# A routing spread over slots: one block from the lightning attention to the first experts

## The chip, the cores and the metric

The kernel runs on one core of one Trainium2 chip. The metric is the device time of one execution in microseconds (us). Of the kernel before, three timed runs are given: 1049.76, 1051.56 and 1060.0 us, so the median is 1051.56 us.

## The reference: what is computed

The input x has 4 batches of 512 tokens of 256 features. Four layers follow, each of them added to x after a layer norm:

```python
x = x + attn_a(layernorm(x))   # "lightning": chunked linear attention with decay, 16 heads
x = x + ffn(layernorm(x))      # experts, first time
x = x + attn_b(layernorm(x))   # softmax attention, 16 query heads, 4 key/value heads
x = x + ffn(layernorm(x))      # experts, second time
```

The ffn has 32 experts. A token's logits are softmaxed, its 8 largest kept, cut where their renormalised sum has reached 0.8 (here at most 7 remain), and the output is the weighted sum over the experts kept of `silu(g) * u @ w_d.T`, with `g, u = split(x @ w_gu.T)`, inner width 96.

## The kernel before, in words

All of x stays in SBUF as X, 16 tiles of 128 tokens, four per batch. The stages are `lightning` (L139), `experts` with the name f (L1363), `attention` (L1635, buffers b_), and `experts` with the name g. `program` (L2235) calls them. A stage writes one instruction stream for each engine inside a Block; leaving a Block drains every engine's queue and lines the engines up. Leaving a `signals` context (L62) clears its semaphores and lines them up again (L72). Before, lightning has a Block and `signals` of its own, and so do the first experts; attention and the second experts share one Block and the semaphores of the routing (`Shared`, L1356).

**Routing.** `Routing` (L898) works on one batch of 512 tokens at a time, in numbered steps. Steps 0 and 1 are the layer norm's statistics (on DVE, with a power on POOL), 2 scales the rows (DVE), 4 and 5 transpose their two halves (PE, ACT), 6 makes the logits (PE, ACT), 3 turns them (PE) and subtracts the largest (DVE), 7 is the exponential (ACT) and the 8 best (DVE), 8 to 10 choose, number and weigh the experts (DVE), 11 counts places (PE), and 12 (DVE) turns them into `index`, the DRAM rows to scatter to, and, for the last batch, into `pads`. Steps 13 to 16 (DVE) count tiles and write `tab`, the list of 128-row tiles that the experts read. POOL then scatters the batch's rows into DRAM, 28 indirect DMAs (L1010) per batch, the first of which waits for `index`.

**Experts.** 144 tiles of 128 rows go through in 72 pairs; the code calls a turn of the loop a slot. In slot u PE transposes pair u, does gate and up of pair u-1, transposes the hidden rows of u-2, and multiplies by `w_d` for u-3; ACT copies and does the silu; DVE "gates" pair u-1 (L1603, which releases PE's transpose of it one slot later). After these the engine does what `steps_at(u)` lists for the slot, in program order: an engine that waits in such a step holds up its own pairs behind it. SP loads the pairs, up to 8 ahead (L1442). Pairs 0 to 11 need the scatters of the first two batches, pairs 12 to 25 also those of the third and its list, pairs 26 to 71 those of the fourth, its list, and 32 stores of empty rows ("pads", L1451) that SP makes in groups of 4 behind its loads of pairs 11, 13, ... 25; the first group waits for `pads`.

POOL's order in the first experts is fixed: the power of step 1 of the last batch, the 24 scatters of the third batch that lightning has not done, the 28 of the last batch, then the results of pairs 0 to 60 (122 indirect DMAs, L1333). Results sit in a ring of 19 pairs until they are scattered.

**What decides which step stands in which slot** is a table written by hand, `together` (L2290). For f it puts steps 0 to 7 of the last batch all in slot 0, ahead of the first pair on every engine, 8 to 12 in slots 1 to 3, then the third batch's list (14, 15, 16 in slots 4 to 6), and the last batch's 13 to 16 in slots 7 to 10. Transposes of steps 4 and 5 write two PSUM banks, 1 and 7 (`bank_route`, L1401); pairs use bank 7 for results too.

Of the kernel before, what the change touches and what calls it, by code (L numbers as in the profile page):

```python
# [25 lines left out]
B, N, D = 4, 512, 256  # L26
TT = N // P
NT = B * TT
# [32 lines left out]
@contextmanager  # L61
def signals(nc):  # L62

    given = []

    def sem(name):
        given.append(nc.alloc_semaphore(name))
        return given[-1]

    yield sem  # L70
    nc.clear_and_free_semaphores(given)
    nc.all_engine_barrier()  # L72
# [63 lines left out]
    return last  # L136


def lightning(nc, X, ident, ps, d, area, routing, xs_dram, tables_loaded, first_loads, x_loaded, load_down):  # L139

# [15 lines left out]
    WITH_POWER = 3  # L158
    IN_DRAIN = 4
    with ExitStack() as ctx:  # L160
        signal = ctx.enter_context(signals(nc))

        def sb(n, shape, dt=F32):
            return ctx.enter_context(nc.sbuf_tensor(f"a_{n}", shape, dt))

# [6 lines left out]
        def weight(n, shape):  # L172
# [73 lines left out]
        consts = [(w_g2, d["Wg2"]), (norm_w, d["norm_w"]), (ld_heads, d["ld_heads"]), (ld_rows, d["ld_rows"]),  # L246
                  (gap, d["gap"]), (causal, d["causal"]), (ahead, d["ahead"]), (left, d["left"]),
                  (head_rows, d["head_rows"]), (diagonal, d["diagonal"])]
        block = ctx.enter_context(nc.Block())

        def some(count):

# [399 lines left out]
        def _(dve):  # L652
# [141 lines left out]
            for u in range(UNITS, UNITS + DRAIN):  # L794
                finish(u // QUADS, u % QUADS, B - 1)
                route(UNITS * (B - 1) + u)


class Norm:
# [556 lines left out]
class Shared:  # L1356


    def __init__(self, block, signal, finished, count):
        self.body, self.sem, self.finished, self.count = block, signal, finished, count  # L1360


def experts(nc, ident, ps, name, routing, w_gu, w_d, xs_dram, results, steps_at, scatters_at, results_at, loads_at,  # L1363
            adds_at, out_rows, wait_weights, shared=None):

# [11 lines left out]
    assert PADS_AT + PADS_EVERY * (E // PADS - 1) < (TILES - PHASES[-1][1]) // 2  # L1379
    LOADED = [COVERED[sum(t >= n for n in (2 * TT, 3 * TT, 3 * TT + TT // 2))] // 2 for t in range(NT)]  # L1380
    with ExitStack() as ctx:
        signal = shared.sem if shared else ctx.enter_context(signals(nc))

        def sb(n, shape, dt=F32):
            return ctx.enter_context(nc.sbuf_tensor(f"{name}_{n}", shape, dt))
# [12 lines left out]
        down_ready, y_ready, pads_stored = sem("down_ready"), sem("y_ready"), sem("pads_stored")  # L1398
        out_stored = sem("out_stored")
        bank_x, bank_gu, bank_h, bank_y = (0, 2), (3, 4), 5, (6, 7)  # L1400
        bank_route = [ps[:, 1, :], ps[:, 7, :], ps[:, 1, :], ps[:, 1, :]]  # L1401
        starts = [sum(tiles for _, tiles in PHASES[:n]) // 2 for n in range(len(PHASES))]
        assert nc.sbuf_base <= RESULTS_AT
        block = shared.body if shared else ctx.enter_context(nc.Block())

        def wait_before(eng):

            if shared:
                eng.wait_ge(shared.finished, shared.count)

        def place(u):

# [67 lines left out]
        @block.tensor  # L1480
        def _(pe):
            def turn(u):
                pe.wait_ge(loaded[u % RING], 32 * (u // RING + 1))
                if u >= 2:
                    pe.wait_ge(xt_sb, u - 1)
                for j in range(2):
                    for k in range(KD):
                        o = (KD * j + k) * P
                        ins = nc.tensor.transpose(ps[:, bank_x[u % 2], o:o + P], xs[:, u % RING, j, k * P:(k + 1) * P],  # L1489
                                                  ident[:, :])  # L1490
                ins.then_inc(turned, 1)

            def gate_up(u):
                experts = experts_of(pe, mybir.EngineType.PE, u)
                pe.wait_ge(xt_sb, u + 1)
                if u >= 2:
                    pe.wait_ge(h_ready, u - 1)
                for j in range(2):
                    for k in range(KD):
                        o = (KD * j + k) * P  # L1500
                        ins = nc.tensor.matmul(ps[:, bank_gu[u % 2], j * GU:(j + 1) * GU], xts[:, u % 2, o:o + P],  # L1501
                                               w_gu[:, k, bass.ds(experts[j] * GU, GU)], start=(k == 0),
                                               stop=(k == KD - 1))
                ins.then_inc(gu_ready, 1)
                return experts

            def turn_hidden(u):
                pe.wait_ge(h_ready, u + 1)
                if u >= 1:
                    pe.wait_ge(ht_sb, u)  # L1510
                for j in range(2):
                    ins = nc.tensor.transpose(ps[:, bank_h, j * P:(j + 1) * P], h[:, u % 2, j, :], ident[:, :])  # L1512
                ins.then_inc(h_turned, 1)

            def down(u, experts):
                pe.wait_ge(ht_sb, u + 1)
                if u >= 2:
                    pe.wait_ge(y_ready, u - 1)
                for j in range(2):
                    ins = nc.tensor.matmul(ps[:, bank_y[u % 2], j * D:(j + 1) * D], hts[:, u % 2, j * P:(j + 1) * P],  # L1520
                                           w_d[:, bass.ds(experts[j] * D, D)], start=True, stop=True)
                ins.then_inc(down_ready, 1)

            held = {}
            wait_before(pe)
            wait_weights(pe)
            for step, f in steps_at(0):
                if not (shared and step == 11):
                    routing.tensor(pe, step, f, bank_route, apart=True)
            for u in range(PAIRS + FLUSH):  # L1530
                if u < PAIRS:
                    turn(u)
                if 0 <= u - 1 < PAIRS:
                    held[u - 1] = gate_up(u - 1)
                if 0 <= u - 2 < PAIRS:
                    turn_hidden(u - 2)
                if 0 <= u - 3 < PAIRS:
                    down(u - 3, held.pop(u - 3))
                if shared and u == 1:
                    routing.tensor(pe, 11, B - 1, bank_route, apart=True)  # L1540
                for step, f in steps_at(u) if u > 0 else ():
                    routing.tensor(pe, step, f, bank_route, apart=True)

        @block.scalar
        def _(act):
# [71 lines left out]
        @block.gpsimd  # L1617
        def _(pool):
            for u in range(PAIRS + FLUSH):
                now = list(scatters_at(u))  # L1620
                if shared and u == 0:
                    f, k = now.pop(0)
                    routing.scatter(pool, f, k, xs_dram)
                for step, f in steps_at(u):
                    routing.gpsimd(pool, step, f)
                for f, k in now:
                    routing.scatter(pool, f, k, xs_dram)
                for v in results_at(u):
                    pool.wait_ge(y_ready, v + 1)
                    results.scatter(pool, v)  # L1630
            if out_rows is None:
                results.wait_scattered(pool, PAIRS - LATER)
# [602 lines left out]
def program(nc, d, out):  # L2235
    x_rows = d["x"].rearrange("b (t p) n -> p (b t) n", p=P)
    out_rows = out.rearrange("b (t p) n -> p (b t) n", p=P)
    with ExitStack() as ctx:
# [5 lines left out]
        X = sb("X", [P, NT, D])  # L2244
# [28 lines left out]
        def load_down(sp, use):  # L2273
            sp.dma_start(w_d[use][:, :], d["Wdown"]).then_inc(down_loaded[use], 16)

        def first_loads(sp, part):
# [5 lines left out]
            for dst, src in loads:  # L2282
# [4 lines left out]
            sp.dma_start(xs_dram[DUMMY:STORED, :].rearrange("(b p) n -> p b n", p=P),  # L2287
                         tables.pad_rows[:, None, :].broadcast_to([P, E, ROW])).then_inc(dummy_stored, 16)

        together = {"f": ((0, 1, 2, 4, 5, 6, 3, 7), (8,), (9, 11), (10, 12), (13,), (14,), (15,), (16,)),  # L2290
                    "g": ((0, 1, 2, 4, 5, 6, 3, 7, 8, 9, 11, 10, 12), (), (13,), (), (14,), (), (15,), (), (16,))}
        placed = {use: 1 + max(u for u, steps in enumerate(together[use]) if 12 in steps) for use in together}

        listed = ((14,), (15,), (16,))

        def steps_at(u, held):

            use = "f" if held else "g"
            if held and placed[use] <= u < placed[use] + len(listed):
                for step in listed[u - placed[use]]:  # L2300
                    yield step, B - 2
                return
            at = u - len(listed) if held and u >= placed[use] else u
            if at < len(together[use]):
                for step in together[use][at]:
                    yield step, B - 1

        def scatters_at(u, scattered, use):

# [46 lines left out]
        for use in ("f", "g"):  # L2356
            with signals(nc) as of_routing, ExitStack() as held:
# [3 lines left out]
                routing = Routing(nc, take, of_routing, f"{use}_route", X, ident, tables, rows, route_xt, tab, pads,  # L2361
                                  index)
                results = Results(nc, lambda n: signal(f"{use}_result_{n}"), X, ys, slots, parts, y_dram)
                shared = None
                if use == "f":
                    lightning(nc, X, ident, ps, d, area, routing, xs_dram, tables_loaded, first_loads, x_loaded,
                              lambda sp: load_down(sp, "f"))
                    scattered = 4
                else:
                    block = held.enter_context(nc.Block())  # L2370
                    finished, count = attention(nc, block, of_routing, X, ident, ps, d, area, turned_area, routing, xs_dram,
                                                held_results, lambda sp: load_down(sp, "g"))
                    shared = Shared(block, of_routing, finished, count)
                    scattered = 18
                final = use == "g"
                experts(nc, ident, ps, use, routing, w_gu, w_d[use], xs_dram, results,
                        lambda u: steps_at(u, not final),
                        lambda u: scatters_at(u, scattered, use), lambda u: results_at(u, scattered, final),
# [83 lines left out]
```

## Time and profile before

| | |
|---|---|
| median of three runs | 1051.56 us (1049.76 to 1060.0) |
| profiled execution, its own time | 1052.99 us |
| span of its trace | 1051.2 us |
| mean granted TensorE clock | 0.925 of full speed |
| busy: PE, DVE, ACT, POOL | 865.4, 580.3, 555.5, 622.1 us |

Lightning ends and the first experts begin at about 256 to 265 us of the span; the first experts end at about 494 us. In the rows further down a line of a timeline begins with its start and its duration; in brackets is how long the engine was idle before it, and what ended that. A name with q behind it (POOLq, SPq) is the engine's instruction queue, which runs ahead of the engine; DRAIN is the wait of a queue for its engine at the end of a block.

### The profile page before, as it was taken

How to read it: one execution, taken by the hardware profiler on the slowest of the kernel's cores; microseconds unless marked ns; L12 is line 12 of the kernel's file. 1: busy time of each engine (PE TensorE's matmuls, PEld its weight loads, DVE VectorE, ACT ScalarE, POOL GpSimd, SP SyncE). 2: the span in 40 equal slices, each digit the busy share in tenths (PEclk: the TensorE clock that was granted, in tenths of full speed). 3: DMA queues.
4: the chain of work that ended last, by engine and by line, in shares of the span. 5: the costliest groups of instructions: out<-in, count | busy, mean ns of one | idle time of the engine just before them, and what ended most of it. 6: DMA issues, size and time to landing. Idle time of an engine off the chain costs nothing.

```text
span 1051.2 us, 20616 instructions
## 1 busy us (share of the span) xinstructions
PE 865.4 (82%) x5512; PEld 654.0 (62%) x5512; DVE 580.3 (55%) x2104; ACT 555.5 (53%) x1124; POOL 622.1 (59%) x600
## 2 busy tenths in 40 slices
PE   5999989883689999997378897878765998999980
PEld 4566656652568899996343443534324998999870
DVE  4566786875563222226776578684646432322675
ACT  6333466651345555554267876685632564655540
POOL 2465548777677777775730010365575777777772
PEclk9999999986799999999569999998987999999995
DMA  9700002262679876674541011124436898767986
GB/s 347 261 1 1 1 31 83 91 240 94 225 254 306 278 246 219 216 242 146 172 140 36 36 36 36 51 88 175 170 130 203 288 296 271 239 219 219 346 273 205
DMA packets 93232, 181.64 MB, mean 173 GB/s; under 512 B 18986, under 2 KB 73789, under 8 KB 92737
## 3 DMA queue, kind: packets, MB, share of 16 engines
q1 hardware_dynamic: 68544, 114.19, 33.8%
q0 software_dynamic: 24576, 66.13, 17.1%
q8 instruction: 50, 0.82, 0.3%
q14 instruction: 62, 0.50, 0.2%
HBM read 96.34 MB, written 92.27 MB: 179 GB/s over the span
## 4 chain that ended last, share of the span: by engine, by line
PE 26%; DVE 10%; issue 7%; POOL 5%; DMA 3%; ACT 2%; DVEq 0%; SPq 0%; POOLq 0%; ACTq 0%
PE ps L1501 7%; PE ps L1520 5%; POOL expert_rows L1010 3%; DVE parts L1350 3%; PE ps L1872 3%; PE ps L1489 2%; PE ps L1860 2%; DMA parts<-result_rows 2%; PE ps L133 2%; PE ps L1512 1%; PE ps L1840 1%; POOL result_rows L1333 1%; DVE X L1353 1%; DVE b_work L2124 1%; DVE b_k_t L2149 1%
## 5 line engine op out<-in xcount | busy, mean ns | idle before, releaser
L1333 POOL DMA_INDIRECT result_rows<-ys,result_slots x288 | 288.0, 1000 | 88.0 <-issue 80.4
L1010 POOL DMA_INDIRECT expert_rows<-route_rows,index x224 | 221.3, 988 | 77.5 <-issue 71.5
L2011 ACT ACTIVATE b_probs<-ps 128x1024 f32<-128x1024 f32 x128 | 127.7, 1031 | 35.4 <-PE ps L1860 34.3
L1501 PE MATMUL ps<-w_gu,g_xts 128*128 x576 | 109.4, 334 | 0.1
L1501 PE MATMUL ps<-w_gu,f_xts 128*128 x576 | 106.7, 329 | 1.3 <-issue 1.3
L1501 PEld LDWEIGHTS ps<-w_gu,g_xts 128*128 128x128 f32 x576 | 95.2, 196 | 1.4 <-issue 1.3
L1501 PEld LDWEIGHTS ps<-w_gu,f_xts 128*128 128x128 f32 x576 | 92.5, 191 | 2.7 <-issue 2.7
L1872 PE MATMUL ps<-b_probs,b_v_pad 128*32 128x512 f32 x512 | 76.3, 671 | 12.9 <-issue 6.7
L1603 DVE SCALAR_TENSOR_TENSOR f_h<-ps,f_xs,f_gate 128x96 f32<-128x96 f32 x144 | 39.1, 313 | 84.3 <-ACT f_gate L1557 82.4
L1568 ACT COPY ys<-ps 128x512 f32<-128x512 f32 x144 | 83.6, 580 | 1.8 <-PE ps L1520 1.8
L1603 DVE SCALAR_TENSOR_TENSOR g_h<-ps,g_xs,g_gate 128x96 f32<-128x96 f32 x144 | 39.0, 313 | 81.1 <-ACT g_gate L1557 73.1
L401 PE MATMUL ps<-a_q_mask,a_k_t 128*128 128x512 f32 x128 | 67.8, 613 | 9.4 <-POOL a_q_mask L611 6.1
L1520 PE MATMUL ps<-g_w_d,g_hts 128*128 x288 | 74.7, 383 | 0.0
L1520 PE MATMUL ps<-f_w_d,f_hts 128*128 x288 | 74.2, 381 | 0.0
L1860 PE MATMUL ps<-b_q_t,b_k_t 64*128 64x512 f32 x256 | 61.9, 508 | 13.5 <-ACT b_probs L2011 11.0
L1350 DVE TENSOR_TENSOR parts<-parts 128x768 f32<-128x768 f32 (+2 forms) x96 | 66.3, 691 | 11.6 <-DMA parts<-result_rows 9.4
L1550 ACT COPY g_xts<-ps 128x512 f32<-128x512 f32 x72 | 42.1, 585 | 38.9 <-PE ps L1489 37.1
L1550 ACT COPY f_xts<-ps 128x512 f32<-128x512 f32 x72 | 42.1, 585 | 38.6 <-PE ps L1489 38.5
L682 DVE TENSOR_TENSOR a_weights<-ps,a_decay 128x512 f32<-128x512 f32 x64 | 44.0, 687 | 31.6 <-PE ps L401 31.1
L1860 PEld LDWEIGHTS ps<-b_q_t,b_k_t 64*128 64x128 f32 x256 | 24.6, 197 | 56.7 <-issue 27.7
L611 POOL TENSOR_TENSOR a_q_mask<-a_q_t,a_head_rows 128x512 f32<-128x512 f32 x36 | 37.4, 1049 | 33.4 <-PE ps L401 29.5
L619 POOL TENSOR_TENSOR a_rrms<-a_ms,a_root 128x16 f32<-128x16 f32 x16 | 47.7, 2982 | 12.1 <-DVE a_ms L746 12.0
(368 smaller groups left out, 1803.1 us busy)
## 6 DMA issues: line engine op xcount, KB each, us to landing
parts<-result_rows SPq DMA_DIRECT2D x32, 896.0 KB, 4.7
f_xs<-expert_rows SPq DMA_DIRECT2D x144, 160.0 KB
g_xs<-expert_rows SPq DMA_DIRECT2D x144, 160.0 KB, 2.9
expert_rows<-pad_rows SPq DMA_DIRECT2D x64, 160.0 KB
w_gu<-in_Wgu SPq DMA_DIRECT2D x1, 6144.0 KB, 18.6
expert_rows<-pad_rows SPq DMA_DIRECT2D x1, 5120.0 KB, 29.7
result_rows<-ys,result_slots POOLq DMA_INDIRECT x288, 3.1
f_w_d<-in_Wdown SPq DMA_DIRECT2D x1, 4096.0 KB, 14.8
```

The source lines that it names most:

```text
L401: nc.tensor.matmul(ps[:, bank_s + q % 2, :], k_t[:, q // 2, n * P:(n + 1) * P], q_mask[:, q % 2, :, :], start=True, stop=True).then_inc(sc ...
L1010: self.nc.gpsimd.indirect_dma_start(xs, bass.IndirectOffsetOnAxis(self.index[:, f, t, r:r + 1].bitcast(U32), 0), self.x_rows(f)[:, t, :], ...
L1333: self.nc.gpsimd.indirect_dma_start(self.y_dram, bass.IndirectOffsetOnAxis(self.slots[:, i, j:j + 1].bitcast(U32), 0), self.ys[:, i, j, :] ...
L1350: self.nc.vector.tensor_tensor(parts[:, 0:pairs, :], parts[:, 0:pairs, :], parts[:, left:left + pairs, :], ALU.add).then_inc(self.folded, 1)
L1501: ins = nc.tensor.matmul(ps[:, bank_gu[u % 2], j * GU:(j + 1) * GU], xts[:, u % 2, o:o + P], w_gu[:, k, bass.ds(experts[j] * GU, GU)], sta ...
L1520: ins = nc.tensor.matmul(ps[:, bank_y[u % 2], j * D:(j + 1) * D], hts[:, u % 2, j * P:(j + 1) * P], w_d[:, bass.ds(experts[j] * D, D)], st ...
L1550: nc.scalar.copy(xts[:, u % 2, :], ps[:, bank_x[u % 2], :]).then_inc(xt_sb, 1)
L1568: nc.scalar.copy(results.ys[:, results.at(u), :, :], ps[:, bank_y[u % 2], :].rearrange("p (j n) -> p j n", j=2)).then_inc(y_ready, 1)
L1603: ins = nc.vector.scalar_tensor_tensor(out=h[:, u % 2, j, 0:INTER], in0=up, scalar=share, in1=gate[:, u % 2, j, :], op0=ALU.mult, op1=ALU. ...
L1860: ins = nc.tensor.matmul(ps[:, 2 * (u % 2) + j, :], k_t[rows, g, st * P:(st + 1) * P], q_t[rows, 2 * g + jp, :], start=True, stop=True)
L1872: ins = nc.tensor.matmul(ps[j * PAD:(j + 1) * PAD, bank_values, :], v_pad[:, st, g, :], probs[:, (2 * i + j // 2) % RING, j % 2, :], start ...
L2011: nc.scalar.activation(probs[:, u % RING, :, :], ps[:, 2 * (u % 2):2 * (u % 2) + 2, :], ACT.Exp, scale=float(HD) ** -0.5).then_inc(exp_don ...
```

## The change

Lightning and the first experts come into one Block, with the semaphores of the routing. Each engine but POOL waits at the top of the experts for lightning's last addition to X (`wait_before`, 16 tiles added). The table for f gets one or two steps per slot: the last batch's steps 0 and 1 in slot 0, 2 and 4 in slot 1, 5 in slot 2, 6 in 3, 3 and 7 in 4, none in 5, 8 in 6, 9 and 11 in 7, 10 in 8, 12 in 9, 13 to 16 in 10 to 13. The third batch's list (14, 15, 16) moves to slots 2, 3 and 5. In f all routing uses PSUM bank 1, so step 5's transposes wait for ACT's copy of step 4's (`apart=False`). The second experts keep their table, banks and waits. When POOL starts the last batch's scatters in its order of instructions is unchanged (behind the third batch's 24).

```diff
-def lightning(nc, X, ident, ps, d, area, routing, xs_dram, ...):
+def lightning(nc, block, signal, X, ident, ps, d, area, routing, xs_dram, ...):
...
-        signal = ctx.enter_context(signals(nc))
...
-        block = ctx.enter_context(nc.Block())
...
+        return y_added, NT
...
-        signal = shared.sem if shared else ctx.enter_context(signals(nc))
+        signal = shared.sem
...
-        bank_route = [ps[:, 1, :], ps[:, 7, :], ps[:, 1, :], ps[:, 1, :]]
+        first_routed = shared.routed_first
+        bank_route = [ps[:, 1, :], ps[:, 7 if first_routed else 1, :], ps[:, 1, :], ps[:, 1, :]]
...
-        block = shared.body if shared else ctx.enter_context(nc.Block())
+        block = shared.body
...
-            if shared:
-                eng.wait_ge(shared.finished, shared.count)
+            eng.wait_ge(shared.finished, shared.count)
...
-                if not (shared and step == 11):
-                    routing.tensor(pe, step, f, bank_route, apart=True)
+                if not (shared.routed_first and step == 11):
+                    routing.tensor(pe, step, f, bank_route, apart=first_routed)
...
-        together = {"f": ((0, 1, 2, 4, 5, 6, 3, 7), (8,), (9, 11), (10, 12), (13,), (14,), (15,), (16,)),
+        together = {"f": ((0, 1), (2, 4), (5,), (6,), (3, 7), (), (8,), (9, 11), (10,), (12,), (13,), (14,), (15,), (16,)),
...
-        listed = ((14,), (15,), (16,))
+        listed = ((), (), (14,), (15,), (), (16,))
         def steps_at(u, held):
-            use = "f" if held else "g"
-            if held and placed[use] <= u < placed[use] + len(listed):
-                for step in listed[u - placed[use]]:
+            table = together["f" if held else "g"]
+            if u < len(table):
+                for step in table[u]:
+                    yield step, B - 1
+            if held and u < len(listed):
+                for step in listed[u]:
                     yield step, B - 2
-                return
-            at = u - len(listed) if held and u >= placed[use] else u
-            if at < len(together[use]):
-                for step in together[use][at]:
-                    yield step, B - 1
...
+                block = held.enter_context(nc.Block())
                 if use == "f":
-                    lightning(nc, X, ident, ps, d, area, routing, ...)
+                    finished, count = lightning(nc, block, of_routing, X, ident, ps, d, area, routing, ...)
...
+                shared = Shared(block, of_routing, finished, count, final)
```

## Rows read from the trace of the kernel before

**Rows 1.** Busy time by stretch: length, PE, PEld, DVE, ACT, POOL busy, PEclk, DMA, GB/s.

```profile
256.00:262.00 6.00, 0.01 (x1) 0.00 (x0) 0.42 (x1) 0.00 (x0) 3.73 (x4) 0.50 0.37 137
273.90:278.00 4.10, 4.10 (x21) 3.77 (x20) 2.09 (x11) 2.88 (x5) 3.19 (x4) 0.66 0.92 303
357.00:494.00 137.00, 135.15 (x852) 125.64 (x852) 48.25 (x204) 79.85 (x191) 102.52 (x105) 1.00 0.71 226
```

**Rows 2.** POOL in time: start, us, line, operation, count, idle before.

```profile
254.55 0.97 POOL L1010 DMA_INDIRECT expert_rows<-route_rows,index  x1 [0.30 <-issue]
259.67 0.97 POOL L1010 DMA_INDIRECT expert_rows<-route_rows,index  x1 [0.31 <-issue]
266.75 1.04 POOL L1002 TENSOR_TENSOR f_route_rstd<-f_route_var_eps,f_route_root 128x4 f32<-128x4 f32 x1 [6.10 <-DVE f_route_var_eps L1078]
297.65 0.97 POOL L1010 DMA_INDIRECT expert_rows<-route_rows,index  x1 [0.30 <-issue]
298.92 0.98 POOL L1010 DMA_INDIRECT expert_rows<-route_rows,index  x1 [0.30 <-issue]
...
490.28 0.97 POOL L1333 DMA_INDIRECT result_rows<-ys,result_slots  x1 [0.30 <-DMA result_rows<-ys,result_slots]
```

**Rows 3.** Queues at line 160, the lightning block's end: ns, start.

```profile
L160 POOLq DRAIN  x1: 8298/8298/8298, 255.2 to 255.2; - x1
```

**Rows 4.** DVE in time, the two instructions around that block end.

```profile
256.05 0.42 DVE L720 TENSOR_TENSOR X<-X,ps 128x256 f32<-128x256 f32 x1 [1.76 <-PE ps L133]
264.62 0.17 DVE L1608 MEMSET f_h<- 128x128 f32 x1 [8.15 <-PEq L72]
```

**Rows 5.** DVE in time, later: routing step 2, step 3, gatings, pads.

```profile
267.82 1.43 DVE L1086 TENSOR_SCALAR route_rows<-X,f_route_mean_var,f_route_rstd 128x256 f32<-128x256 f32 x4 [1.16 <-POOL f_route_rstd L1002]
274.10 0.29 DVE L1091 TENSOR_REDUCE f_route_top<-ps 128x4 f32<-128x128 f32 x1 [4.85 <-PE ps L1038]
278.26 0.54 DVE L1603 SCALAR_TENSOR_TENSOR f_h<-ps,f_xs,f_gate 128x96 f32<-128x96 f32 x2 [0.50 <-ACT f_gate L1557]
290.05 0.17 DVE L1184 TENSOR_SCALAR pads<-f_route_count 128x32 int32<-128x32 f32 x1
...
302.24 0.54 DVE L1603 SCALAR_TENSOR_TENSOR f_h<-ps,f_xs,f_gate 128x96 f32<-128x96 f32 x2
```

**Rows 6.** PE in time, first experts.

```profile
269.51 1.94 PE L1025 MATMUL ps<-ident,route_rows 128*128 128x128 f32 x8 [13.50 <-DVE route_rows L1086]
273.86 1.91 PE L1489 MATMUL ps<-ident,f_xs 128*128 128x128 f32 x8
282.98 1.56 PE L1501 MATMUL ps<-w_gu,f_xts 128*128 x8
...
357.84 0.66 PE L1489 MATMUL ps<-ident,f_xs 128*128 128x128 f32 x4 [1.24 <-DMA f_xs<-expert_rows]
```

**Rows 7.** ACT in time, its table load.

```profile
276.41 1.28 ACT L1557 ACT_TABLE_LOAD   x1
```

**Rows 8.** SP's queue in time, same stretch (merged issues).

```profile
265.57 27.64 SPq L1442 DMA_DIRECT2D f_xs<-expert_rows  x24
293.73 2.27 SPq L1451 DMA_DIRECT2D expert_rows<-pad_rows  x4
...
302.37 2.69 SPq L1442 DMA_DIRECT2D f_xs<-expert_rows  x4
354.46 110.17 SPq L1442 DMA_DIRECT2D f_xs<-expert_rows  x88
```

**Rows 9.** SP's waits, 256 to 520 us: total us, times, longest.

```profile
SPq L1438 <- DMA expert_rows<-pad_rows: 3.3, 1, 3.3
SPq L72 <- PEq L72: 1.6, 3, 0.7
```

**Rows 10.** End of the first experts: line 1381's queue, ns, start.

```profile
L1381 POOLq DRAIN  x1: 3487/3487/3487, 492.8 to 492.8; - x1
```

**Rows 11.** All engines in time, there: ACT's last copy.

```profile
493.47 0.59 ACT L1568 COPY ys<-ps 128x512 f32<-128x512 f32 x1 [0.33 <-PE ps L1520]
```

More of the change, by code:

```diff
@@ L136, in product, with lightning @@
     return last
-def lightning(nc, X, ident, ps, d, area, routing, xs_dram, tables_loaded, first_loads, x_loaded, load_down):
+def lightning(nc, block, signal, X, ident, ps, d, area, routing, xs_dram, tables_loaded, first_loads, x_loaded, load_down):
     HH = H // KD
@@ L1356, with __init__ @@
 class Shared:
-    def __init__(self, block, signal, finished, count):
-        self.body, self.sem, self.finished, self.count = block, signal, finished, count
+    def __init__(self, block, signal, finished, count, routed_first):
+        self.body, self.sem, self.finished, self.count, self.routed_first = block, signal, finished, count, routed_first
 def experts(nc, ident, ps, name, routing, w_gu, w_d, xs_dram, results, steps_at, scatters_at, results_at, loads_at,
-            adds_at, out_rows, wait_weights, shared=None):
+            adds_at, out_rows, wait_weights, shared):
     RING = 8
@@ L1538, in _ @@
                     down(u - 3, held.pop(u - 3))
-                if shared and u == 1:
+                if shared.routed_first and u == 1:
                     routing.tensor(pe, 11, B - 1, bank_route, apart=True)
                 for step, f in steps_at(u) if u > 0 else ():
-                    routing.tensor(pe, step, f, bank_route, apart=True)
+                    routing.tensor(pe, step, f, bank_route, apart=first_routed)
         @block.scalar
@@ L1620, in _ @@
                 now = list(scatters_at(u))
-                if shared and u == 0:
+                if shared.routed_first and u == 0:
                     f, k = now.pop(0)
@@ L2363, in program @@
                 results = Results(nc, lambda n: signal(f"{use}_result_{n}"), X, ys, slots, parts, y_dram)
-                shared = None
+                block = held.enter_context(nc.Block())
                 if use == "f":
-                    lightning(nc, X, ident, ps, d, area, routing, xs_dram, tables_loaded, first_loads, x_loaded,
-                              lambda sp: load_down(sp, "f"))
+                    finished, count = lightning(nc, block, of_routing, X, ident, ps, d, area, routing, xs_dram,
+                                                tables_loaded, first_loads, x_loaded, lambda sp: load_down(sp, "f"))
                     scattered = 4
                 else:
-                    block = held.enter_context(nc.Block())
                     finished, count = attention(nc, block, of_routing, X, ident, ps, d, area, turned_area, routing, xs_dram,
                                                 held_results, lambda sp: load_down(sp, "g"))
-                    shared = Shared(block, of_routing, finished, count)
                     scattered = 18
                 final = use == "g"
+                shared = Shared(block, of_routing, finished, count, final)
                 experts(nc, ident, ps, use, routing, w_gu, w_d[use], xs_dram, results,
```

## The prediction

> **What bounds the kernel now.** I read four views: busy time by stretch, for who is full where; each engine's own order of time across the seam from lightning to the first experts; the queues at the two block ends; and SP's waits.
>
> Between lightning's last work and the first pair nearly everything stands still: PE does nothing from 256 to 262 us [rows 1]. DVE adds the last tile to X at 256.05, done 256.47, and its next instruction is at 264.62 [rows 4]. The block's end does that: POOL's queue has to drain, from 255.2 for 8.3 us, so to 263.5 [rows 3], because POOL still works off four scatters of the third batch, the last at 259.67 [rows 2]. Then all of routing steps 0 to 7 run alone, PE's transposes at 269.51 and the first pair's only at 273.86 [rows 6].
>
> Once the pairs run, two engines are full: from 357 to 494 PE is busy 135.15 of 137 us [rows 1], and POOL issues indirect DMAs without a gap, from the last batch's first at 298.92 to the last result at 490.28 [rows 2]: 28 and 122 of them are 149 intervals of 1.284 us. The stage ends with POOL's queue: its drain from 492.8 lasts to 496.3 [rows 10], while ACT's last copy is done at 494.06 [rows 11]. So what the change is worth is read from one moment: **when POOL gets the last batch's index**. SP has a second moment tied to the same step, the pads, behind which the pairs from 26 on stand: PE waited there for the load at 357.84 [rows 6], after SP's wait of 3.3 us for stored pads [rows 9].
>
> **The change, part by part.**
>
> *Block end removed.* PE's first transposes need the first two batches' rows in DRAM and a load. The last of those scatters is issued at 254.55 [rows 2]; all scatters have landed by 263.5, 3.8 us after the last began, so this one has by 258.4 at the latest, and 256.47 is the earliest since SP waits for X. SP issues its first load 0.95 us after the barrier let go (265.57 less 264.62) [rows 4, 8], and a load takes 3.4 us to reach PE (354.46 to 357.84) [rows 6, 8]. Pair 0 turns between 260.8 and 262.7; I take 262.0, towards the late end, the drain being the only row that shows scatters finished. That is 11.9 us before the old 273.86.
>
> *POOL's head start.* With no drain it does the power of step 1 right behind its last lightning scatter, at 260.8; the statistics, first on DVE from 256.5, are ready by then. Before, the power was at 266.75 [rows 2]. From it to the last batch's first scatter took 32.2 us, the third batch's 24 scatters back to back, so POOL can take the last batch at 293.0, 5.9 us earlier, if the index is there.
>
> *Routing spread over slots.* DVE's order is: gate a pair, then the slot's steps, then gate the next. Before, from the gating of pair 0 at 278.26 to that of pair 6 at 302.24 DVE did steps 8, 9, 10 with 12, and 14, 15, 16, one slot each: 24.0 us, or 4.0 a slot [rows 5], where PE alone needs 2.9 (135.15 us for 852 matmuls [rows 1], 18 of them a pair). These instructions all stand ahead of the last batch's index now, since the third batch's list moved from behind step 12 to slots 2, 3 and 5, and 2, 3 and 7 come between pairs as well. In order:
>
> Pair 0 is gated 4.4 us after its turn, as before (273.86 to 278.26) [rows 5, 6]: 266.4. Slot 1: the gating 0.54, step 2 1.43 [rows 5], 0.26 to PE (267.82 plus 1.43, to 269.51), four transposes 0.97 (half of 1.94), pair 2's turn and pair 1's gate and up 0.66 and 1.56 [rows 6], silu and start of the gating 0.57 (from the table load's end, 277.69, to 278.26) [rows 5, 7]: 6.0, as PE must finish step 4 before it takes the next pair. Pair 1 is gated at 272.4. Slots 2, 3, 5, 6, 7, 8 and the 12 of slot 9 are the six old slots: 24.0. Slot 4, steps 3 and 7: before, from step 3's start to the next gating 4.16 [rows 5], with the old gating's 0.54 ahead 4.7, and one table load in it. The exponential between two silus now makes two; a load is 1.28 [rows 7], partly behind step 3; I take 5.2 between 4.7 and 6.0. Another gating, 0.5, ahead of step 12. **Index and pads: 266.4 + 6.0 + 24.0 + 5.2 + 0.5 = 302.1**, against 290.05 before [rows 5].
>
> The bounds: pair 0 at 260.8, slot 1 at the common 4.0, slot 4 at 4.7 give 298.4. Pair 0 at 262.7, slot 4 at 6.0, and PE at half clock through the next slots, where pairs 1 to 3 cost perhaps 1 us more each, give 306.6.
>
> *What is late next.* POOL, idle since 293.0, starts the last batch's scatters at 302.2 instead of 298.92: **3.3 us later**, for the rest of the stage, since the 150 DMAs behind it have no gap to make it good. SP has loaded pairs 0 to 11 and stands at the pads, with the loads of pair 12 and all later ones queued behind that wait. It stores pads from 302.6 for 2.27 and loads pair 12 from 305.4 (the gap of 0.5 as between 293.21 and 293.73), against 302.37 [rows 8]: 3.0 later, and so pair 26 and the rest, ACT's end at 497.1, still ahead of POOL's drain at 499.6. Pairs 0 to 11 turn earlier, which nobody needs: their results wait for POOL in the ring.
>
> *The rest.* One line-up of semaphores fewer at the experts' end: the three in the stretch cost SP 1.6 [rows 9], so 0.5 gained. The shared transposing bank makes step 5 wait for ACT's copy, but it stands a slot later, so nothing; without that slot it would cost PE the copy, under 1 us. DVE's waits of steps 8 and 12 for PE are covered by a pair as before. Attention and the second experts keep their tables and waits: nothing.
>
> **The sum:** 3.3 less 0.5, 2.8 us slower. On the profiled execution, 1052.99 (span 1051.2 and 1.8 around it), this gives 1055.8; that one stands 1.4 above the median, from which it would be 1054.4. I take 1055. The bounds of the index give -0.9 to +7.2, so 1050.5 to 1060.2.
>
> **The rivals.**
>
> *The head start gets through.* If the index is there by 293.0, POOL never stops: 5.9 and 0.5 gained, 1046 (1051.56 and 1052.99 less 6.4, rounded). It needs every slot ahead of step 12 to shrink to about 2.9 us. For it: PE alone can do that, and SP's and PE's idle stretch really goes. Against: six slots in a row took 4.0 with the same steps between the same pairs [rows 5]. The price of being between is linear: below 298.8 each us of index is a us gained.
>
> *The clock stays low.* It is 0.50 from 256 to 262 and still a mean 0.66 from 273.9 to 278, though PE was busy all of that [rows 1]; 0.50 is 1.2 GHz. The new order has PE wait for DVE in slots 1 to 8. At half clock a pair's 2.9 us become up to 5.7, more than DVE's 4.0, so 1.7 a slot; for six slots 10 more on the index: 1065. It decides if PE isn't at full clock by pair 3. Against: at half clock PE is itself the full engine, and before, the rise came in a stretch in which PE was kept busy without a break (4.10 of 4.10). The Trainium skill, TensorE: Matmul & The Clock Gate, Part 1, has it that the throttled state is the default and activity releases it. By that rule waits scattered among the pairs speak against this change; the trace agrees that the low clock came with the idle seam.
>
> *The merge doesn't bring the first pair forward as far.* If the first loads wait for everything in POOL's queue (263.5), pair 0 turns at 267.9, and the index comes 5.9 later: 1061. Against: the third batch's scatters have a semaphore of their own, which these loads don't wait for.
>
> **The numbers.** Chances: the forecast (index between 297.5 and 307) 0.67, the head start 0.13, the clock 0.11, the late first pair 0.09. One per cent, 10.5 us, is about what can be told from no change. A gain over 1% is beyond any case here, since POOL's head start is only 5.9: 0.02. Slower by over 1% needs the clock's case, at 1062 or above: 0.09. Within 1%: 0.89. The range reaches down into the head start, 1047, and up past the late pair, 1061.5.
>
> **What would show it.** Right: after the seam pair 0 turns near 262; POOL idle some 9 us before the last batch's first scatter, at 302; pads stored then; slots of 4 us; POOL's last result 3 us later than 490.28. Wrong: index before 298.8, or a wait of POOL for something else; PE at 0.5 beyond 275; the stage's end set by PE.

## The result, and the profile after

The changed kernel takes 1058.1 us (median of 20 runs), the kernel before 1051.38 (20 runs). Run against run the ratio is **1.0047, 95% interval 1.0032 to 1.0063**: about 5 us slower (the two medians by themselves lie 6.7 us apart), inside the one per cent that was called no change, and on the slower side as forecast. The profiled execution took 1057.97 us, 5.0 more than the one of before; its span is 1056.2.

Here is the changed kernel's order of time, from the seam to the start of the attention (start, duration, engine, line, what).

```profile
258.24 25.19 SPq L1441 DMA_DIRECT2D f_xs<-expert_rows  x24
...
260.65 1.04 POOL L1001 TENSOR_TENSOR f_route_rstd<-f_route_var_eps,f_route_root 128x4 f32<-128x4 f32 x1
...
261.63 1.09 PE L1488 MATMUL ps<-ident,f_xs 128*128 128x128 f32 x4 [5.64 <-DMA f_xs<-expert_rows]
...
264.06 1.12 PE L1488 MATMUL ps<-ident,f_xs 128*128 128x128 f32 x4 [1.34 <-DMA f_xs<-expert_rows]
...
264.97 2.90 PE L1500 MATMUL ps<-w_gu,f_xts 128*128 x8
...
268.39 0.54 DVE L1602 SCALAR_TENSOR_TENSOR f_h<-ps,f_xs,f_gate 128x96 f32<-128x96 f32 x2 [6.48 <-ACT f_gate L1556]
...
274.71 0.54 DVE L1602 SCALAR_TENSOR_TENSOR f_h<-ps,f_xs,f_gate 128x96 f32<-128x96 f32 x2 [4.19 <-ACT f_gate L1556]
...
281.04 0.54 DVE L1602 SCALAR_TENSOR_TENSOR f_h<-ps,f_xs,f_gate 128x96 f32<-128x96 f32 x2
...
281.28 1.28 ACT L1059 ACT_TABLE_LOAD   x1
...
285.37 0.54 DVE L1602 SCALAR_TENSOR_TENSOR f_h<-ps,f_xs,f_gate 128x96 f32<-128x96 f32 x2
...
291.37 0.97 POOL L1009 DMA_INDIRECT expert_rows<-route_rows,index  x1 [0.30 <-issue]
...
301.71 0.18 DVE L1179 TENSOR_SCALAR index<-f_route_cum 128x28 int32<-128x28 f32 x1
...
301.80 0.17 DVE L1183 TENSOR_SCALAR pads<-f_route_count 128x32 int32<-128x32 f32 x1
...
302.47 1.93 SPq L1450 DMA_DIRECT2D expert_rows<-pad_rows  x4
...
303.46 0.97 POOL L1009 DMA_INDIRECT expert_rows<-route_rows,index  x1 [11.12 <-issue]
...
305.56 2.54 SPq L1441 DMA_DIRECT2D f_xs<-expert_rows  x4
...
358.62 2.21 SPq L1441 DMA_DIRECT2D f_xs<-expert_rows  x2
...
363.02 0.66 PE L1488 MATMUL ps<-ident,f_xs 128*128 128x128 f32 x4 [0.90 <-DMA f_xs<-expert_rows]
...
495.44 0.97 POOL L1332 DMA_INDIRECT result_rows<-ys,result_slots  x1 [0.30 <-issue]
...
498.65 0.58 ACT L1567 COPY ys<-ps 128x512 f32<-128x512 f32 x1 [0.32 <-PE ps L1519]
...
503.30 0.09 DVE L985 MEMSET g_route_prob<- 128x32 f32 x1 [4.47 <-PEq L72]
```

The seam is gone: SP loads at 258.24 and PE turns pair 0 at 261.63, 12 us before the old 273.86 [rows 6]. POOL does the power at 260.65, and the 24th scatter of the third batch begins at 291.37. Then it stands still, because DVE writes the index only at 301.71 and the pads at 301.80, 12 us later than before [rows 5]. POOL resumes at 303.46 against 298.92, and its last result is issued at 495.44 against 490.28 [rows 2]. SP's loads of pairs from 26 on begin at 358.62 against 354.46 [rows 8], and PE turns pair 26 at 363.02 against 357.84 [rows 6].

SP's waits in the stage (total us, times, longest) show where the pads held it, and the wait for the one line-up of semaphores that is left, which alone cost SP 1.4 us where the three of before cost 1.6 [rows 9]:

```profile
SPq L1446 <- DVE pads L1183: 18.6, 1, 18.6
...
SPq L72 <- PEq L72: 1.4, 1, 1.4
```

POOL's queue drains at the end of the stage for the same 3.5 us as before [rows 10], from 498.0 and not 492.8 (two block ends on one line; the shortest and the first are this one's):

```profile
L2354 POOLq DRAIN  x2: 3497/9219/14941, 498.0 to 1028.9; - x2
```

The attention's first instruction in the kernel before, which answers to the one at 503.30, so 5.6 us earlier:

```profile
497.71 0.09 DVE L986 MEMSET g_route_prob<- 128x32 f32 x1 [4.07 <-PEq L72]
```

### The profile page after: what moved, and what is told of

Read it like the earlier page. It is cut to its first block, busy times and chain, and to the rows that moved or that the text cites. A ratio compares the mean times of both kernels' runs of the same rounds, so it can differ in the third digit from the quotient of the medians.

```text
span 1056.2 us, 20585 instructions
## 1 busy us (share of the span) xinstructions
PE 874.7 (83%) x5512; PEld 658.7 (62%) x5512; DVE 580.0 (55%) x2104; ACT 557.5 (53%) x1126; POOL 622.3 (59%) x600
## 4 chain that ended last, share of the span: by engine, by line
PE 23%; issue 9%; DVE 8%; POOL 6%; DMA 3%; ACT 1%; SPq 1%; DVEq 0%; POOLq 0%; ACTq 0%
PE ps L1500 7%; POOL expert_rows L1009 5%; PE ps L1519 4%; DVE parts L1349 3%; PE ps L1871 3%; PE ps L1488 2%; DMA parts<-result_rows 2%; PE ps L1859 2%; PE ps L133 2%; PE ps L1511 1%; PE ps L1839 1%; POOL result_rows L1332 1%; DVE X L1352 1%; ACT b_probs L2010 1%; DVE b_k_t L2148 1%
## 5 line engine op out<-in xcount | busy, mean ns | idle before, releaser
L1500 PE MATMUL ps<-w_gu,f_xts 128*128 x576 | 111.2, 338 | 3.0 <-issue 1.8
L1500 PEld LDWEIGHTS ps<-w_gu,f_xts 128*128 128x128 f32 x576 | 96.2, 198 | 5.2 <-issue 5.0
L1488 PE MATMUL ps<-ident,f_xs 128*128 128x128 f32 x288 | 46.0, 285 | 14.4 <-DMA f_xs<-expert_rows 14.4
## 6 DMA issues: line engine op xcount, KB each, us to landing
expert_rows<-pad_rows SPq DMA_DIRECT2D x1, 5120.0 KB, 29.7
```

## The experiments

Two readings were set against each other and against the merge of the blocks as such. By the first, the end of the stage follows POOL's first scatter of the last batch; by the second, it follows SP's pads and pair 26. In every fence below, the attention's first instruction (`g_route_prob`) stands for the end of the stage. The lines are each kernel's order of time, where nothing else is said.

**The merge alone.**

```diff
-together f: ((0, 1), (2, 4), (5,), (6,), (3, 7), (), (8,), (9, 11), (10,), (12,), ...)
+together f: ((0, 1, 2, 4, 5, 6, 3, 7), (8,), (9, 11), (10, 12), (13,), ...)
-listed = ((), (), (14,), (15,), (), (16,))
+listed = ((14,), (15,), (16,))   # from slot 4 on, as before; banks 1 and 7 as before
```

> One block and one set of semaphores as in the changed kernel, but the old table (steps 0 to 7 in slot 0), the old places of the third batch's list and the two old banks. Index theory (the stage ends a fixed time after POOL can start the last batch's scatters): the power of step 1 comes at 260.7 instead of 266.75, so the index at about 284, ahead of POOL, which then never stops; first scatter of the last batch at 292.7, last result at 484.3, attention begins near 492: 5.5 us faster than the kernel before, ratio 0.995. Rival, the merge itself costs (one stream, more semaphores cleared at once): not faster than before, ratio 1.000 or above.

Measured: 0.9956 (0.9927 to 0.9984), faster than before.

```profile
284.37 0.18 DVE L1183 TENSOR_SCALAR pads<-f_route_count 128x32 int32<-128x32 f32 x1
...
292.89 0.98 POOL L1009 DMA_INDIRECT expert_rows<-route_rows,index  x1 [0.30 <-issue]
...
491.98 0.09 DVE L985 MEMSET g_route_prob<- 128x32 f32 x1 [4.47 <-PEq L72]
```

Pads at 284.37, POOL's first scatter of the last batch at 292.89 without a pause ahead of it, attention at 491.98. The merge doesn't cost; it gives what POOL's head start was worth, 5.7 us at the attention's start (497.71 to 491.98), and the old table lets it through. By the ratios to the kernel before, this version beats both kernels.

**The table alone.**

```diff
 # the kernel before, two blocks
-together f, listed: as before
+together f, listed: as in the changed kernel; one bank, apart=False
```

> Two blocks as before, but the new table, the new places of the list and the one bank. Index theory: the first load again at 265.6, so pair 0 turns near 269, 7.3 us later than in the changed kernel, and everything behind it: index near 309, POOL's first scatter of the last batch near 310.8; ratio to before 1.0115, 12 us slower. Rival, the merge costs and the table is free: ratio 1.000.

Measured: 1.0107 (1.0064 to 1.015).

```profile
307.98 0.17 DVE L1184 TENSOR_SCALAR pads<-f_route_count 128x32 int32<-128x32 f32 x1
...
308.88 0.97 POOL L1010 DMA_INDIRECT expert_rows<-route_rows,index  x1 [10.05 <-DVE index L1180]
...
509.01 0.09 DVE L986 MEMSET g_route_prob<- 128x32 f32 x1 [1.82 <-PEq L72]
```

The table is the whole loss, and with the old seam ahead of it it costs 11 us: pads at 307.98, attention at 509.01. This edit holds the single bank too, which was not tried apart. In the changed kernel's trace it held nothing up: PE took step 5's transposes at 274.26, 2 us after ACT had copied step 4's (271.61, 0.58 us). The two parts add up to about the change, -0.44% and +1.07% against +0.47%.

**The list in DVE's idle time.**

```diff
-listed = ((), (), (14,), (15,), (), (16,))
+listed = ((14, 15, 16),)
```

> The changed kernel with the third batch's list (14, 15, 16) in slot 0, where DVE stands idle from 258.6 to 268.4 before the first pair. Slots 2, 3 and 5 took 3.6, 2.7 and 4.1 us from gating to gating; without the list each falls to PE's own pace of 2.8, so the index comes about 2 us earlier, at 299.8. Index theory: POOL's first scatter of the last batch 2 us earlier and the whole 2 us faster than the changed kernel, ratio to before 1.003. If DVE's work alone set the slots: 5.7 us, ratio 0.999. Rival, the index doesn't set the end: as the changed kernel, 1.005.

Measured: 1.0038 (1.0008 to 1.0068). By the ratio this can't be told from the changed kernel; the trace can tell.

```profile
273.72 0.54 DVE L1602 SCALAR_TENSOR_TENSOR f_h<-ps,f_xs,f_gate 128x96 f32<-128x96 f32 x2 [2.84 <-ACT f_gate L1556]
...
298.39 0.18 DVE L1183 TENSOR_SCALAR pads<-f_route_count 128x32 int32<-128x32 f32 x1
...
300.04 0.97 POOL L1009 DMA_INDIRECT expert_rows<-route_rows,index  x1 [7.26 <-issue]
...
500.13 0.09 DVE L985 MEMSET g_route_prob<- 128x32 f32 x1 [6.09 <-PEq L72]
```

Index and pads came 3.4 us earlier than in the changed kernel (pads 298.39 against 301.80), POOL's scatter 3.4 and the attention 3.2 earlier. But 1.0 of it was there already when pair 1 was gated (273.72 against 274.71), ahead of every slot that had held the list; PE's clock had risen earlier in this execution (see *Pair 0* below). The slots behind gave 2.4, near the 2 expected and well under the 5.7 of DVE's work.

**The pads later, POOL untouched.**

```diff
-PADS_AT, PADS_EVERY = 11, 2
+PADS_AT, PADS_EVERY = 17, 1    # first experts only
```

> The changed kernel, but in the first experts SP stores the pads behind the loads of pairs 17 to 24, a group each, and not behind 11, 13, ... 25. SP then doesn't stand before pair 12's load until the index is there (18.6 us in the changed kernel), and pair 26 can turn some 10 us earlier, near 350. POOL's work is the same. Index theory: no change against the changed kernel, ratio to before 1.005. Rival, the pads and SP set the end: the 5 us come back, ratio 1.000.

Measured: 1.0029 (1.0003 to 1.0055).

```profile
304.63 0.17 DVE L1183 TENSOR_SCALAR pads<-f_route_count 128x32 int32<-128x32 f32 x1
...
306.29 0.97 POOL L1009 DMA_INDIRECT expert_rows<-route_rows,index  x1 [13.25 <-issue]
...
348.42 26.87 SPq L1441 DMA_DIRECT2D f_xs<-expert_rows  x24
...
362.34 0.60 PE L1488 MATMUL ps<-ident,f_xs 128*128 128x128 f32 x4
...
497.27 0.59 ACT L1567 COPY ys<-ps 128x512 f32<-128x512 f32 x1 [0.32 <-PE ps L1519]
...
506.09 0.09 DVE L985 MEMSET g_route_prob<- 128x32 f32 x1 [8.63 <-PEq L72]
```

One of DVE's waits in the stage (total us, times, longest):

```profile
DVE result_slots L1593 <- DMA result_rows<-ys,result_slots: 17.7, 7, 11.0
```

SP's loads go on at 348.42 with pair 25 and at 350.24 with pair 26, 8.4 us earlier than in the changed kernel. Yet PE turned pair 26 only at 362.34, against 363.02, and not near 350 as expected. The ring was in the way: DVE waited 11.0 us ahead of pair 19, whose place in the ring of 19 pairs comes free when POOL has scattered the results of pair 0, and POOL does that behind the last batch's scatters. So the late index holds the pairs a second time, through POOL. The edit still tells the readings apart. Pair 26 was 0.7 us and ACT's last copy (497.27) 1.4 us earlier than in the changed kernel, but the attention came 2.8 later, with POOL: 199.8 us lie between POOL's first scatter of the last batch (306.29) and the attention (506.09), as 199.8 do in the changed kernel (303.46 to 503.30). In this execution the index itself came 2.8 later. The ratio excludes the 1.000 of the second reading only narrowly.

**Results ahead of the last batch, on POOL.**

```diff
 def early_pairs(scattered, use):
+    if use == "f":
+        return 4
```

> The changed kernel, but POOL scatters the results of pairs 0 to 3 (8 indirect DMAs, some 10.3 us) before the last batch's scatters, in the 11.1 us in which it waits for the index. The last batch's scatters then start where they did (303.5) and the 114 results left end 10 us earlier, at 485. Index theory with one bound only (POOL's queue from the index on): 10 us faster than the changed kernel, ratio to before 0.995. With a second bound behind it (SP's pads hold pair 26 to about 363, so ACT's last copy stays near 499.2): only some 2 us faster, attention begins near 501, ratio 1.003.

Measured: 1.0048 (1.002 to 1.0076): nothing gained.

```profile
301.59 0.97 POOL L1332 DMA_INDIRECT result_rows<-ys,result_slots  x1 [0.30 <-issue]
...
303.99 0.98 POOL L1009 DMA_INDIRECT expert_rows<-route_rows,index  x1 [1.43 <-DVE index L1179]
...
362.31 0.66 PE L1488 MATMUL ps<-ident,f_xs 128*128 128x128 f32 x4 [2.20 <-DMA f_xs<-expert_rows]
...
484.92 0.97 POOL L1332 DMA_INDIRECT result_rows<-ys,result_slots  x1 [0.30 <-issue]
...
499.32 0.59 ACT L1567 COPY ys<-ps 128x512 f32<-128x512 f32 x1 [0.28 <-PE ps L1519]
...
501.73 0.09 DVE L985 MEMSET g_route_prob<- 128x32 f32 x1 [2.23 <-PEq L72]
```

POOL's idle time is filled (its eighth result at 301.59, the last batch at 303.99) and its last result comes 10.5 us earlier, at 484.92. But PE turned pair 26 at 362.31, ACT's last copy is at 499.32 (363.02 and 498.65 in the changed kernel), and the attention begins at 501.73, only 1.6 earlier. So there is a second bound, the pads and pair 26, some 2 us behind the first.

**Both at once.**

```diff
+early_pairs: 4 for f
+PADS_AT, PADS_EVERY = 17, 1    # first experts only
```

> The changed kernel with both edits: pairs 0 to 3 scattered by POOL before the last batch, and the pads stored behind the loads of pairs 17 to 24. Both holds of the index on the end are loosened: POOL's last result near 485, pair 26 near 350 and ACT's last copy near 486 to 488. Index theory with two bounds: attention begins near 493, 10 us earlier than in the changed kernel, ratio to before 0.9955, about what the merge alone gives. If something else holds the end (results' ring, PE's clock): no better than the early results alone, 1.003.

Measured: 0.996 (0.9935 to 0.9986): by the two ratios 0.9% (9 us) faster than the changed kernel, faster than before, and level with the merge alone.

```profile
305.14 0.98 POOL L1009 DMA_INDIRECT expert_rows<-route_rows,index  x1 [1.96 <-DVE index L1179]
...
354.08 0.65 PE L1488 MATMUL ps<-ident,f_xs 128*128 128x128 f32 x4 [2.84 <-DMA f_xs<-expert_rows]
...
486.44 1.51 POOL L1332 DMA_INDIRECT result_rows<-ys,result_slots  x1 [0.30 <-issue]
...
494.02 0.58 ACT L1567 COPY ys<-ps 128x512 f32<-128x512 f32 x1 [0.29 <-PE ps L1519]
...
496.43 0.09 DVE L985 MEMSET g_route_prob<- 128x32 f32 x1 [2.23 <-PEq L72]
```

Pair 26 turned at 354.08, 8.9 us earlier than in the changed kernel, though not near 350 (SP's load of it began at 351.14); with four pairs scattered early the ring held nobody. ACT's last copy, begun at 494.02 and done at 494.60, now ends the stage; POOL's last result was issued at 486.44 and its queue had drained by 494.0, so the two bounds lie 0.6 us apart. The attention begins at 496.43, 6.9 us earlier than in the changed kernel, where 10 was expected; the index in this execution came 2.4 us later, and the execution lay 1.8 us above the version's median of 1048.04. Neither edit alone gave anything that the ratios show; together they give 0.9%. That is what two nearly equal bounds with one cause look like: the late index holds POOL's queue and SP's queue both, and POOL's queue holds the pairs through the ring as well.

## Why the prediction was right

**The moment that decides.** Between POOL's first scatter of the last batch and the attention's first instruction lie 198.8 us before [rows 2], 199.8 in the changed kernel, 199.1 with the merge alone, 200.1 with the table alone, 200.1 with the list in slot 0 and 199.8 with the late pads, while that scatter itself moved within a range of 16 us (292.89 to 308.88). This alone doesn't settle it, since SP's pads move with the index: from PE's turn of pair 26 to the attention it is 139.9 us before [rows 6], 140.3 in the changed kernel and 139.4 with early results. The late pads settle it for the changed kernel: there the attention followed POOL and not pair 26. Where POOL was relieved, pair 26 and ACT's last copy took over, and POOL's distance fell to 197.7 (early results) and 191.3 (both edits).

**Pair 0.** Forecast to turn at 262.0, it did at 261.63. It was gated at 268.39, not 266.4: 6.8 us after its turn and not 4.4. Of the 2.4 more, 1.5 is pair 1's load, which let PE turn pair 1 only at 264.06, so that gate and up of pair 0 began 3.3 us after its turn and not 1.8. The other 0.8 is the clock: those matmuls took 2.90 us at 264.97, at half clock, and 2.06 before, where the clock rose among them (a mean of 0.66 [rows 1]):

```profile
275.68 2.06 PE L1501 MATMUL ps<-w_gu,f_xts 128*128 x8
```

The granted clock in the changed kernel is the column ahead of the last two:

```profile
262.00:270.00 8.00, 4.53 (x16) 3.45 (x14) 1.61 (x6) 2.78 (x4) 6.17 (x7) 0.50 0.91 312
...
270.00:278.00 8.00, 7.54 (x56) 7.11 (x56) 2.74 (x15) 3.43 (x8) 6.17 (x7) 0.80 0.85 281
...
278.00:303.00 25.00, 22.71 (x154) 20.28 (x143) 18.09 (x112) 14.79 (x33) 10.97 (x12) 1.00 0.35 116
```

It was 0.50 (1.2 GHz) until 270, 0.80 in the mean until 278 and 1.00 (2.4 GHz) from there. PE stood 2.58 us for step 2 until 270.45 and then ran on without a pause, and the clock rose meanwhile (0.50 from 272 to 273, 0.87 from 273 to 274). This moment is not the same in all executions. The middle stretch with the list in slot 0, and then with the late pads:

```profile
270.00:278.00 8.00, 7.19 (x61) 6.42 (x62) 2.52 (x13) 3.71 (x10) 6.17 (x7) 1.00 0.90 302
...
270.00:278.00 8.00, 6.84 (x30) 6.75 (x31) 2.89 (x15) 2.80 (x6) 5.87 (x7) 0.54 0.84 290
```

Gate and up of pair 1 took 1.47 us in the first of these, 2.77 in the second and 1.99 in the changed kernel, and from pair 0's gating to pair 1's it was 4.9, 7.1 and 6.3. With the table alone and with early results the clock had risen to 1.00, and fell back to 0.50 after PE had stood 2.5 and 2.6 us for step 2 (ahead of 275.99 and of 270.48). So the rival of the low clock has about 1 us in the changed kernel, 0.8 here and at most 0.3 in slot 1, and from one execution to the next slot 1 differed by up to 2.2; the 10 us it was priced at never came. The Trainium skill, TensorE: Matmul & The Clock Gate, Part 1, has activity release the throttled state; the trace agrees, for the clock rose while PE ran on from 270.45. That waits speak against the new table was true in kind, by the two executions in which the clock fell again, and small in size.

**The walk over the slots.** From pair 0's gating to pair 1's 6.3 us, forecast 6.0. From there to the pads 27.1 (274.71 to 301.80), forecast 29.7: the six old slots were 0.3 us shorter each, and slot 4 took 4.33 (281.04, from the gating of pair 3, to 285.37) and not 5.2. There the exponential's table load, at 281.28, ran in part beside DVE's step 3, DVE standing 0.9 us for the exponential, and the second load, at 283.38, beside step 7. That the pads came at 301.80, forecast 302.1, is luck in part: pair 0's gating was 2.0 us later than forecast, slot 1 took 0.3 more, and the slots from 2 on took 2.6 less.

**What was mis-sized.** The whole was 5.6 us at the attention's start and 5.0 in the span, forecast 2.8. The path was right and three terms of the sum were off. POOL's DMA began 1.57 us after the index was written (301.89 to 303.46); the forecast had it at once: 4.5 us late for 3.3. POOL's 150 DMAs took 192.0 us against 191.4, 0.6 more. And the line-up that was dropped from the end gave no 0.5 us: from the end of the last drain to the attention it took 1.8 us (501.5 to 503.30) against 1.4 (496.3 [rows 10] to 497.71), so 0.4 was lost. The table alone, with two blocks, shows 1.4 us as well, and every version with one block 1.8. One clearing of both stages' semaphores is not cheaper than two; why wasn't tried.

**SP.** Pads at 302.47 and pair 12's load at 305.56, forecast 302.6 and 305.4; SP stood 18.6 us for the pads. The forecast carried 3.0 us on to the end. It was 5.2 at pair 26 and at ACT's last copy (498.65 against 493.47 [rows 11]), for SP took 53.1 us from pair 12's load to pair 26's against 52.1 [rows 8] and the load then 4.4 us to PE against 3.4. That POOL's drain would still end the stage held.

**The rivals.** The head start did not get through. The merge alone shows that its price of 6.4 us was nearly right, 5.7 at the attention's start and 4.6 by the ratio, and the table spent it. The first pair was not late.

## What to carry to other kernels

Before steps are spread between other work to let that start earlier, find who waits for the last of them: if it is a queue that never catches up, as POOL's here, each step costs its own time plus all the work put in front of it, and an earlier start of the rest is worth nothing. And when a late event holds two queues, taking away one hold may show nothing, as here, where only both at once did.

## What the runs showed of the hardware that was not expected

- Where POOL had to wait for the index, its indirect DMA began at one of two distances after the index was written: 0.81 or 0.82 us with the table alone, with early results and with both edits, 1.56 or 1.57 in the changed kernel, with the list in slot 0 and with the late pads. What decides between them was not tried.
- PE's granted clock in the first slots differed between executions of nearly the same work (means of 1.00, 0.80 and 0.54 from 270 to 278 us), and slot 1 took 4.9, 6.3 and 7.1 us with it. A difference of 1 to 2 us in the index between two versions is not yet one of their tables.
- The part of the span behind the attention's first instruction, the same code in every version, took 548.1 us (early results) to 553.5 (before) in the profiled executions. A difference of 3 us in this stage is read from the trace, not from one execution's time.
